# A graph attention layer on eight cores: another order for adjacency codes, value scaling and loads

**Trace summary.** How to read it: one execution, slowest core, us unless ns; L and a number is a source line. 1 busy time by engine, 2 the same in 40 slices (tenths; PEclk the granted TensorE clock), 3 DMA queues, 4 the chain that set the end, 5 groups by cost and what they waited for, 6 DMA issues and landing times.

```text
span 222.1 us, 5369 instructions; the slowest of 8 cores (215.9 to 222.1 us)
## 1 busy us (share of the span) xinstructions
PE 170.8 (77%) x2261; PEld 160.9 (72%) x2261; DVE 181.3 (82%) x326; ACT 157.6 (71%) x206; POOL 29.3 (13%) x28
## 2 busy tenths in 40 slices
PE   7197696789574799389765999999789698999800
PEld 2197596689464698378765999899689598989800
DVE  0320759999964998799969999979998997999992
ACT  2427369952595968997499698999949968992222
POOL 1348245940000000000000000000004000000031
PEclk9769758969997699979995899999999999999965
DMA  2999968999999575135361020020000220000005
GB/s 68 211 243 214 387 150 160 176 403 200 285 224 294 215 228 183 64 97 167 120 238 49 0 99 3 0 99 0 3 0 3 78 98 21 3 0 3 3 0 189
DMA packets 11607, 27.64 MB, mean 124 GB/s; under 512 B 896, under 2 KB 5568, under 8 KB 11584
## 3 DMA queue, kind: packets, MB, share of 16 engines
q1 hardware_dynamic: 11584, 27.30, 42.4%
HBM read 25.17 MB, written 2.13 MB: 123 GB/s over the span
## 4 chain that ended last, share of the span: by engine, by line
DVE 27%; ACT 25%; PE 20%; DMA 14%; issue 7%; SPq 4%; ACTq 0%; DVEq 0%
ACT sign L480 23%; PE banks L1052 15%; DMA adj_in<-adjT 14%; DVE neg L641 6%; DVE pos L635 4%; DVE adj_code L605 3%; DVE tsum L680 3%; PE banks L1020 3%; DVE scaled L664 2%; SPq L337 2%; DVE stats L814 2%; PE banks L1009 2%; DVE xT_sb L824 1%; DVE val_rows L670 1%; PE banks L1038 1%
## 5 line engine op out<-in xcount | busy, mean ns | idle before, releaser
L1052 PE MATMUL banks<-val_rows,pos 128*128 128x130 f16 x1024 | 105.7, 227 | 30.2 <-issue 12.2
L480 ACT ACTIVATE sign<-s_bc,big_d 128x1024 fp8e4<-128x1024 f32 x113 | 119.2, 1135 | 0.0
L1052 PE MATMUL banks<-val_rows,neg 128*128 128x130 f16 x1024 | 105.6, 227 | 0.0
L1052 PEld LDWEIGHTS banks<-val_rows,pos 128*128 128x128 fp8e4 x1024 | 72.3, 101 | 34.9 <-issue 23.2
L1052 PEld LDWEIGHTS banks<-val_rows,neg 128*128 128x128 fp8e4 x1024 | 73.5, 101 | 0.0
L635 DVE TENSOR_TENSOR pos<-sign,adj_code 128x1024 int32<-128x1024 int32 x32 | 39.9, 1246 | 9.3 <-issue 9.1
L641 DVE SCALAR_TENSOR_TENSOR neg<-sign,adj_code 128x1024 int32<-128x1024 int32 x32 | 40.9, 1277 | 0.0
L605 DVE TENSOR_SCALAR adj_code<-adj_in 128x1024 uint8<-128x1024 int32 x32 | 23.5, 759 | 16.3 <-DMA adj_in<-adjT 16.3
L410 POOL TENSOR_TENSOR rstd<-var_eps,minus_half 128x3 f32<-128x3 f32 (+2 forms) x4 | 5.1, 1264 | 165.4 <-DVE var_eps L820 165.3
L680 DVE SCALAR_TENSOR_TENSOR tsum<-banks,lift,tsum 128x130 f32<-128x130 f32 x64 | 17.7, 344 | 0.1
L496 ACT ACTIVATE val_rows<-scaled 128x1040 f16<-128x1040 f32 x6 | 6.6, 1093 | 14.9 <-DVE scaled L664 14.9
(11 more groups left out here) (84 smaller groups left out, 116.8 us busy)
## 6 DMA issues: line engine op xcount, KB each, us to landing
adj_in<-adjT SPq DMA_DIRECT2D x32, 512.0 KB, 9.9
s_bc<-s_rows SPq DMA_DIRECT2D x7, 512.0 KB, 5.0
xT_sb<-xT SPq DMA_DIRECT2D x4, 512.0 KB, 11.5
xT_sb<-x SPq DMA_DIRECT2D x2, 1024.0 KB, 9.7
out<-xT_sb SPq DMA_DIRECT2D x5, 256.0 KB, 3.0
out<-xT_sb SPq DMA_DIRECT2D x2, 384.0 KB, 2.7
w_aug<-w SPq DMA_DIRECT2D x1, 256.0 KB, 3.1
neg<-a_src SPq DMA_DIRECT2D x1, 128.0 KB, 5.3
```

Of the source, the lines that this page charges most:

```text
L480: a = act.activation(sign[:, m % SRING, i, :].bitcast(F8), s_bc[:, u % SBR, :], ACT.Relu, bias=big_d[:, h, CJ * c + i:CJ * c + i + 1], sca ...
L1052: i = pe.matmul(slot_of(u, it, g), mask[:, m % RING, k, it * P:(it + 1) * P].bitcast(F8), val_rows[:, u % H, g, j, :], start=(j == 0 and i ...
```

**Starting point.**

| what | value |
| --- | --- |
| time, median of 3 runs | 224.49 us (224.31 to 225.47) |
| time of the profiled execution | 224.03 us |
| span of its slowest core, number 1 | 222.1 us |
| spans of the 8 cores | 215.9 to 222.1 us |
| VectorE (DVE) busy | 181.3 us, 82% |
| TensorE (PE) busy | 170.8 us, 77% |
| ScalarE (ACT) busy | 157.6 us, 71% |
| issue of the load of unit 4's row of s (SyncE's timeline) | 111.81 us |
| chain that ended last, by engine | DVE 27%, ACT 25%, PE 20%, DMA 14%, issue 7%, SyncE's queue 4% |

**Reference program.**

```python
Wh = (X @ W).reshape(B, N, H, F)
e_src = jnp.einsum('bnhf,hf->bnh', Wh, a_src)
e_dst = jnp.einsum('bjhf,hf->bjh', Wh, a_dst)
e = jax.nn.leaky_relu(e_src[:, :, None, :] + e_dst[:, None, :, :], 0.2)
e = jnp.where((A > 0)[..., None], e, -1e9)
alpha = jax.nn.softmax(e, axis=2)
Hout = jax.nn.elu(jnp.einsum('bijh,bjhf->bihf', alpha, Wh)).reshape(B, N, H * F)
x = _layernorm(x + Hout, axis=-1)
```

**Modification.** It reorders the work and changes no operation. On SyncE the load of unit 3's row of s comes first, and the two loads of x stand before and after the first 6 tiles of the second half. On VectorE the 16 codes of the second half, spread over chunks 4 to 15 before, stand in chunks 12 to 18 (3, 3, 2, 2, 2, 2, 2), and the scaling of the next head's values in chunks 0 and 1 of a unit, their low parts in chunks 2 and 3. On ScalarE the roundings of a head stand after the signs of chunks 2 and 3 of a unit, the exponential of a unit's head after the signs of the first chunk of the second unit after it, and the signs of chunk 4 before the second rounding of head 1.

```diff
+            load_s(3)
             sp.wait_ge(proj2_made, NR2)
             sp.wait_ge(xsum_steps, NX - 1)
             sp.wait_ge(squares_made, H + NX)
-            for half in range(2):
-                sp.dma_start(res[:, half * NI:(half + 1) * NI, :], ...
-            for n in range(NJ, NJ + NJ // 2):
+            load_res(0)
+            for n in range(NJ, NJ + ARING):
                 load_adj(n)
-            load_s(3)
-            for n in range(NJ + NJ // 2, 2 * NJ):
+            load_res(1)
+            for n in range(NJ + ARING, 2 * NJ):
                 load_adj(n)
             for u in range(4, NU):
                 load_s(u)
...
             head_highs(1, 0)
-            head_highs(1, 1)
             for m in range(NCH, M):
                 signs(m)
...
-                if u < H - 1 and c in (1, 3):
-                    head_highs(u + 1, c // 2)
-                if c == 3:
-                    head_exp(u - 1)
+                if u < H - 1 and c >= 2:
+                    head_highs(u + 1, c - 2)
+                if c == 0 and u >= 2:
+                    head_exp(u - 2)
+                if m == NCH:
+                    head_highs(1, 1)
+            head_exp(NU - 2)
...
             pos_mask(2)
+            head_scale(1, 0)
             neg_mask(2)
+            head_scale(1, 1)
...
-            head_scale(1, 0)
             signs(3)
...
             pos_mask(3)
-            head_scale(1, 1)
             neg_mask(3)
             head_lows(1, 0)
             signs(NCH)
...
-            head_lows(1, 1)
...
             def coded_by(m):
-                return NJ + min(NJ * (m + 1 - NCH) // (3 * NCH), NJ)
+                c = min(max(m - NCH * (H - 1) + 1, 0), 7)
+                return NJ + (0, 3, 6, 8, 10, 12, 14, NJ)[c]
...
+                if m == NCH:
+                    head_lows(1, 1)
                 neg_mask(m)
...
                 for n in range(coded_by(m - 1), coded_by(m)):
                     code(n)
                 if u < H - 1:
-                    if c == 0:
-                        head_scale(u + 1, 0)
-                    if c == 2:
-                        head_lows(u + 1, 0)
-                        head_scale(u + 1, 1)
-                    if c == 3:
-                        head_lows(u + 1, 1)
+                    if c < 2:
+                        head_scale(u + 1, c)
+                    else:
+                        head_lows(u + 1, c - 2)
```

More of the change, by code:

```diff
@@ L330, in load_s, with load_res @@
                              ).then_inc(s_loaded[u % SBR], 16)
+            def load_res(half):
+                sp.dma_start(res[:, half * NI:(half + 1) * NI, :], x_tiles[:, half * NI:(half + 1) * NI, :]
+                             ).then_inc(res_loaded[half], 16)
             sp.dma_start(w_aug[:, :, SD:SD + D], w.rearrange("(c p) d -> p c d", p=P)).then_inc(w_loaded, 16)
@@ L356, in _ @@
             sp.wait_ge(squares_made, H + NX)
-            for half in range(2):
-                sp.dma_start(res[:, half * NI:(half + 1) * NI, :], x_tiles[:, half * NI:(half + 1) * NI, :]
-                             ).then_inc(res_loaded[half], 16)
-            for n in range(NJ, NJ + NJ // 2):
+            load_res(0)
+            for n in range(NJ, NJ + ARING):
                 load_adj(n)
-            load_s(3)
-            for n in range(NJ + NJ // 2, 2 * NJ):
+            load_res(1)
+            for n in range(NJ + ARING, 2 * NJ):
                 load_adj(n)
```

**Effect.** Run time went up by 1.8%.

The changed kernel takes 228.88 us (median of 4 runs, 226.77 to 230.53), the kernel before 224.40 us in the same comparison: a ratio of 1.0179 with a 95% interval of 1.0120 to 1.0239. It is slower, by about 4 us.

The account below looks back on a forecast made before the run. VectorE and ScalarE in turn were taken as the bound. Chunk 13 some 14 us earlier, much given back to the late row, left 3.5 us, unit 4's codes about paid: 224.5 - 3.5 = 221.0 us, range 216.5 to 225.0.

Parts of the forecast that it names:

- Chunk 5's mask 7 us earlier and chunk 13's 14 us earlier: VectorE, units 1 to 3: no first-tile wait, earlier signs and fewer codes bring these masks some 7 and 14 us forward.
- The signs of chunk 4: ScalarE, ahead of the second conversion: the signs of chunks 4 and 5 can start about 5 us earlier than 59.79 us.
- Chunk 16's mask ready to start near 121 us but for its signs: VectorE, start of unit 4: with seven codes instead of four after chunk 13, the mask could start near 121, not 133.23 us.
- The late row: SyncE, unit 4's s row behind the last tile's load: VectorE idles about 9 us and chunk 16 starts near 130.
- The sum: Whole kernel: some 3.5 us are left as gain, 224.5 - 3.5 = 221.0 us.
- The six codes of unit 4 paid by the waits that go: VectorE, unit 4: its six codes cost 4 us, about paid by the waits for heads that go.
- The way to the slower side that was named: Unit 4's row lands as late as 9.1 us and late units run behind: about 226.5 us; chance of slower 0.15.
- a lower clock of the matrix engine: Matrix engine, part of the slower case of about 226.5 us: it idles during the late landing and its clock falls.

**Why the prediction was wrong.**

Forecast were 221.0 us and a faster kernel; 228.9 us were measured, and a slower one.

The main cause: the load of unit 4's row of s stands on SyncE behind the load of the last adjacency tile, which waits for a buffer that the tenth code of the second half frees. Moving the codes to units 3 and 4 moved that code to the end of chunk 15, right in front of the first signs that need the row. VectorE stood still for 12.4 to 15.0 us there on the eight cores. With that one load issued ahead of the tiles, and nothing else changed, the kernel took 213.2 us, 5.1% less than the kernel before.

Step by step:

- Chunk 5's mask 7 us earlier and chunk 13's 14 us earlier, by waits and codes that go from ahead of them: right. On core 1, the slowest before, they came 6.9 and 14.8 us earlier (64.81 and 104.95 us), and over the eight cores chunk 13 came 12.1 us earlier in the mean. The signs of chunk 4 came 8.0 us earlier on core 1 (51.84 us), not 5.
- Chunk 16's mask ready to start near 121 us but for its signs: right, the codes ahead of it ended near 120.3 us on core 1.
- The late row: the mechanism was foreseen, and the size of its landing was the step that failed. The sum took 1 us of issues, 3.4 to 5.0 us of landing and 4.2 us of signs, which is 8.6 to 10.2 us, and went on with about 9 us. Measured on core 1: 0.4 us to the row's issue, 8.5 us of landing, 4.4 us of signs with their starts, 13.3 us in all. So about 4.3 of the 7.9 us between forecast and time (13.3 instead of 9 us) lie in this term. The landing was taken from the lower half of the rows of the kernel before: 3.4 us was a row issued by itself near 128 us, 5.0 us the median, while two rows issued near 30 us, with tiles right behind them, had taken 6.2 and 9.1 us. After the change, on core 2, then the slowest, two tiles of 512 KB had been issued in the last microsecond ahead of the row and two more in the 3.5 us ahead of that. With the row held late in the kernel before, when none of the core's tiles were under way, it landed in 3.9 us.
- The six codes of unit 4 paid by the waits that go: right. From chunk 16's mask to chunk 31's 69.4 us passed instead of 69.0. With the order of the values changed alone, and these codes in their old places, it was 66.1 us on seven of the eight cores, so the waits gave back 2.9 us and the codes took 3.3.
- The rest, some 3.6 us, comes of reading one core. Core 1 itself went from 222.1 to 222.7 us where the sum had 3.5 us less, which is 4.1 us off, about what the late row's term missed. But after the change core 2 is the slowest, at 227.3 us, and the mean of the spans rose by only 3.0 us (219.1 to 222.2). Core 2's chunk 2 started at 53.04 us, against 45.0 to 48.4 us on the others, after waits for tiles of the first half, whose loads both kernels issue in the same order. Core 1 also had most to win: its wait for the first tile of the second half was 3.47 us, that of the other seven at most 2.4 us. These parts were read from the traces and not tried by themselves; why core 2 was late stays open.
- The way to the slower side that was named, a landing of 9.1 us and 226.5 us of time, is nearly what happened: the landing took 8.5 us, and up to 13 us in the kernel before with only the codes and loads reordered. It was given too small a chance. What was named beside it, a lower clock of the matrix engine, shows no cost: TensorE's granted clock was 0.63 and 0.69 of full in the two stretches of 10 us from 130 and 140 us on, but VectorE was busy for 9.97 of the 10 us from 140 us on and so not held by it there.

The two halves of the change are worth very different things. The values' order alone gave 216.0 us (a ratio of 0.964 to the kernel before); the order of codes and loads alone, with the late row, 239.1 us (1.056); with the row early, both together 213.2 us (0.949). So the order of codes and loads seems to add some 2.8 us to the values', but the intervals of these two ratios overlap. A late row alone, in the kernel before, cost 7.1 us.

**What to carry to other kernels.**

When work is moved that frees a buffer, follow the queue that waits for it: every load behind the waiting one in the same program moves along, also those that have nothing to do with the buffer. Put a load that is ready early in front of loads that wait for buffers. And price its landing by rows that landed amid such traffic, not by the median of the profile before.

**What the runs showed of the hardware.**

A load of 512 KB into all partitions (a row of s) took 3.9 us to land in the kernel before with the row held late, when none of the core's tiles were under way, 8.5 us in the changed kernel behind four tiles of 512 KB issued in the 4.5 us ahead of it, and about 13 us in the kernel before with only the codes and loads reordered (each on that run's slowest core; over all cores 3.5 to 5.9, 6.8 to 10.2 and 7.3 to 13.1 us). In the 10 us from 120 us on, the core's DMA engines were 90% busy in the changed kernel and moved 203 GB/s (stretches of core 2, its slowest):

```profile
120.00:130.00 10.00, 8.09 (x139) 7.91 (x136) 4.95 (x7) 0.00 (x0) 0.00 (x0) 1.00 0.90 203
130.00:140.00 10.00, 0.00 (x0) 0.00 (x0) 1.70 (x2) 6.05 (x7) 0.00 (x0) 0.63 0.63 214
140.00:150.00 10.00, 7.05 (x80) 6.58 (x81) 9.97 (x20) 10.00 (x12) 0.00 (x0) 0.69 0.01 2
```

(The columns are the stretch, busy us and count of PE, its weight loads, VectorE, ScalarE and GpSimd, the granted clock, the DMA share and GB/s.) The page "DMA: Bandwidth & Descriptors" of the Trainium skill, section "Queues, rings and completion order", says that a DMA engine takes the descriptors of one issuing queue in ring order. The 8.5 us behind tiles against 3.9 us without agree with that. All eight cores load at about the same time, though, and how much of the landing is the own queue and how much the other cores was not tried.

TensorE, idle for 14.5 us in the changed kernel, began chunk 16 at the lower of its two levels, 1.2 GHz (granted clock 0.50 from 142 to 146 us): sets of four matmuls started every 0.43 us. From 146.4 us on they started every 0.23 us, at 2.4 GHz (granted clock 1.00 from 147 us on; its timeline, core 2):

```profile
142.62 0.59 PE L1056 MATMUL banks<-val_rows,pos 128*128 128x130 f16 x4 [14.54 <-issue]
143.01 0.64 PE L1056 MATMUL banks<-val_rows,neg 128*128 128x130 f16 x4
143.44 0.64 PE L1056 MATMUL banks<-val_rows,pos 128*128 128x130 f16 x4
...
146.41 0.40 PE L1056 MATMUL banks<-val_rows,pos 128*128 128x130 f16 x4
146.64 0.39 PE L1056 MATMUL banks<-val_rows,neg 128*128 128x130 f16 x4
```
